# Opening of a Mamba-plus-FFN layer: order of the constants' transfers, of two small ScalarE operations and of the projections

### Which function is being tuned?

```python
xn = _layernorm(x, axis=-1)
# selective scan, N = 16 states, R = 128
xz = jnp.einsum('btd,rd->btr', xn, W_xproj)          # 160 columns: 128 + 16 + 16
delta_r, B_mat, C_mat = xz[..., :r], xz[..., r:r+n], xz[..., r+n:]
delta = jax.nn.softplus(jnp.einsum('btr,dr->btd', delta_r, W_dt) + b_dt)
A = -jnp.exp(A_log)
h = exp(delta * A) * h + delta * B * xn              # for every token, in order
attn = sum_n(h * C) + xn * D_param
# FFN with weights reduced to their sign
hidden = relu((xn @ sign(up_w).T) * up_scale)        # 8192 wide
ffn = (hidden @ sign(down_w).T) * down_scale * output_scale
x = x + attn + ffn
```

### What does the change do?

The loads of `wx` and `wdt` are issued by SyncE behind the four loads of `x`, each with a semaphore of its own. `cv` and `idb` are issued first on ScalarE, and have semaphores of their own too; the other seven constants follow and keep `s_cst`. The chain of the statistics now waits for `cv`, the first transposes for `idb`, the casts of `wx` and `wdt` on GpSimd for the load of each. The two ScalarE constants `negA` and `dsos` (three small instructions), made after the second normalisation before, are made after the sixteenth. The projections of a block of 128 tokens, which stood behind the block's last transposes in TensorE's list, stand two groups of transposes further on for blocks 0, 1 and 2; block 3's stay at the end.

```diff
--- before.py
+++ after.py
@@ -122,6 +122,7 @@
             return Sem(stk, nc, name)
 
         s_cst = sem("s_cst")
+        s_cv, s_idb, s_wx, s_wdt = sem("s_cv"), sem("s_idb"), sem("s_wx"), sem("s_wdt")
         s_x0 = [sem(f"s_x0{i}") for i in range(4)]
         s_pe, s_act, s_dve, s_pool = sem("s_pe"), sem("s_act"), sem("s_dve"), sem("s_pool")
         s_ld = [sem(f"s_ld{i}") for i in range(NLD + 11)]
@@ -173,14 +174,14 @@
 
         for ts in range(4):
             tk["x0", ts] = dma(x0(ts), x_d[ts * 128:(ts + 1) * 128, :], s_x0[ts])
+        tk["wx_ld"] = dma(wx_f, wx_d[:, :], s_wx)
+        tk["wdt_ld"] = dma(wdt_f, wdt_d[:, :], s_wdt)
 
         def const(to, of):
             return done(ACT.dma_start(to, of), s_cst, 16)
 
-        const(idb[:, :], idb_d[:, :])
-        const(cv_sb[:, :], cv_d[:, :])
-        const(wx_f, wx_d[:, :])
-        const(wdt_f, wdt_d[:, :])
+        tk["cv"] = done(ACT.dma_start(cv_sb[:, :], cv_d[:, :]), s_cv, 16)
+        tk["idb"] = done(ACT.dma_start(idb[:, :], idb_d[:, :]), s_idb, 16)
         const(negA[:, :], alog_d[:, :])
         const(bdt_sb[:, :], bdt_d[:, :])
         const(dpar_sb[:, :], dpar_d[:, :])
@@ -192,9 +193,12 @@
             name=nc.get_next_instruction_name(), act_func_set_id=6, ins=[], outs=[]))
 
         def make_constants():
-            need(POOL, tk["cst"])
+            need(POOL, tk["wx_ld"])
             tk["wx"] = done(POOL.tensor_copy(wx_sb[:, :], wx_f), s_pool)
+            need(POOL, tk["wdt_ld"])
             tk["wdt"] = done(POOL.tensor_copy(wdt_sb[:, :], wdt_f), s_pool)
+        def more_constants():
+            need(ACT, tk["cst"])
             t = done(ACT.activation(negA[:, :], negA[:, :], AF.Exp), s_act)
             need(ACT, t)
             done(ACT.mul(negA[:, :], negA[:, :], cv_sb[:, 2:3]), s_act)
@@ -300,7 +304,7 @@
                                                      accum_out=ln[:, c:c + 1]), s_act)
                     need(DVE, tk["x0", ts])
                     tk["sum0"] = done(DVE.reduce_sum(ln[:, 8 + c:9 + c], buf, axis=AX.X), s_dve)
-            need(ACT, tk["cst"], tk["junk"])
+            need(ACT, tk["cv"], tk["junk"])
             for fn in chain:
                 fn()
             for i in range(16):
@@ -312,7 +316,7 @@
                     s_act)
                 if i == 1:
                     make_constants()
-                need(PE, tk["xnt", 0, i], tk["cst"], past("ev0", i - 2))
+                need(PE, tk["xnt", 0, i], tk["idb"], past("ev0", i - 2))
                 for b in range(4):
                     o = (i % 2) * 512 + b * 128
                     ins = PE.transpose(ps_trs[i % 2][:, b * 128:(b + 1) * 128],
@@ -325,7 +329,11 @@
                 if g == 3:
                     need(SP, tk["ev0", i])
                     tk["xs", 0] = dma(scr_x[0, ts], xn[:, ts * 2048:(ts + 1) * 2048], s_xs)
-                    need(PE, tk["ev0", i], tk["wx"])
+                if i == 15:
+                    more_constants()
+
+                for ts in ([i // 4 - 1] if i % 4 == 1 and i > 4 else [3] if i == 15 else []):
+                    need(PE, tk["xT_ev", 0, ts], tk["wx"])
                     for lo, hi, o in ((128, 160, 512), (0, 128, 0)):
                         for c in range(NDC):
                             ins = PE.matmul(
```

### Where does the old version spend its time?

The page is one execution under the profiler, slowest core; times in us unless marked ns, Lnnn a source line. Parts: engine busy times, 40 slices in busy tenths (PEclk is TensorE's granted clock), DMA queues, the critical chain, the costliest instruction groups (busy, mean ns, idle before and its releaser), DMA issues.

```text
span 4347.6 us, 71720 instructions; the slowest of 8 cores (4325.6 to 4347.6 us)
## 1 busy us (share of the span) xinstructions
PE 3998.4 (92%) x20096; PEld 1938.8 (45%) x20096; DVE 3846.6 (88%) x3353; ACT 2615.5 (60%) x4677; POOL 3884.5 (89%) x3102
## 2 busy tenths in 40 slices
PE   3777777699999999999999999999999999999999
PEld 2333333244544445444544445444454445544444
DVE  3887787699999999999999999899999999999997
ACT  4997776666546665466546665466654765545543
POOL 2999897699989999899999999899999999999997
PEclk9999998899999999999999999999999999999999
DMA  6998999967888678877888778877788777886776
GB/s 197 293 276 221 273 301 310 289 168 191 212 222 221 167 190 218 234 196 174 204 244 203 186 181 208 242 191 185 182 231 224 186 184 196 216 212 146 171 188 169
DMA packets 620362, 924.12 MB, mean 213 GB/s; under 512 B 109216, under 2 KB 371648, under 8 KB 615360
## 3 DMA queue, kind: packets, MB, share of 16 engines
q1 hardware_dynamic: 553872, 681.97, 51.5%
q0 software_dynamic: 64512, 234.91, 29.0%
q10 hardware_dynamic: 1584, 2.65, 0.2%
HBM read 566.78 MB, written 117.70 MB: 157 GB/s over the span
## 4 chain that ended last, share of the span: by engine, by line
PE 40%; DVE 16%; DMA 15%; issue 13%; POOL 8%; ACT 4%; SPq 3%; DVEq 0%; ACTq 0%; POOLq 0%
PE ps_f L685 36%; DVE ps_h L539 13%; POOL Bu L524 6%; DMA acc<-w_t 6%; SPq L158 3%; DMA ld<-w 3%; PE ps_z L612 2%; POOL acc L594 2%; DVE w_t L573 1%; DMA wr<-scr_w 1%; DMA scr_z<-xz 1%; DMA scr_w<-wr 1%; ACT wr L642 1%; PE ps_m L427 1%; ACT ps_h L516 1%
## 5 line engine op out<-in xcount | busy, mean ns | idle before, releaser
L524 POOL TENSOR_TENSOR Bu<-u,bct 128x512 f32<-128x512 f32 x2048 | 2375.4, 1201 | 156.6 <-DVE ps_h L539 118.7
L539 DVE TENSOR_TENSOR_SCAN ps_h<-ps_h,st,Bu 128x512 f32<-128x512 f32 x1536 | 1903.3, 1276 | 97.7 <-POOL Bu L524 52.4
L685 PE MATMUL ps_f<-hid,wr 128*128 128x512 bf16 x8192 | 1860.6, 385 | 137.5 <-ACT st L550 63.2
L685 PE MATMUL ps_f<-xn,wr 128*128 128x512 bf16 x8192 | 1850.7, 383 | 147.1 <-ACT wr L642 62.4
L516 ACT ACTIVATE ps_h<-delta,negA 128x512 f32<-128x512 f32 x2048 | 1331.2, 682 | 510.0 <-DVE w_t L573 315.1
L685 PEld LDWEIGHTS ps_f<-xn,wr 128*128 128x128 fp8e4 x8192 | 792.6, 99 | 1144.8 <-issue 262.3
L685 PEld LDWEIGHTS ps_f<-hid,wr 128*128 128x128 fp8e4 x8192 | 804.6, 99 | 1100.8 <-issue 217.0
L573 DVE TENSOR_TENSOR w_t<-ps_h,bct 128x1024 f32<-128x1024 f32 x768 | 940.5, 1225 | 96.4 <-DMA acc<-w_t 13.4
L586 POOL TENSOR_TENSOR acc<-acc,w_t 128x1024 f32<-128x1024 f32 x320 | 753.0, 2353 | 21.3 <-DMA acc<-w_t 13.3
L539 DVE TENSOR_TENSOR_SCAN ps_h<-ps_h,Bu 128x512 f32<-128x512 f32 x512 | 603.1, 1217 | 129.1 <-POOL Bu L524 73.2
L550 ACT COPY st<-ps_h 128x2 f32<-128x2 f32 x768 | 119.3, 155 | 813.6 <-DVE w_t L573 540.3
(11 more groups left out here) (65 smaller groups left out, 1299.8 us busy)
## 6 DMA issues: line engine op xcount, KB each, us to landing
acc<-w_t POOLq DMA_DIRECT2D x448, 512.0 KB, 6.8
wr<-scr_w SPq DMA_DIRECT2D x896, 256.0 KB, 4.3
ld<-w SPq DMA_DIRECT2D x140, 512.0 KB, 9.2
ld<-x SPq DMA_DIRECT2D x99, 512.0 KB, 4.9
scr_w<-wr SPq DMA_DIRECT2D x128, 256.0 KB, 9.9
xz<-x SPq DMA_DIRECT2D x128, 256.0 KB, 7.1
scr_z<-xz SPq DMA_DIRECT2D x128, 256.0 KB, 5.6
zf<-scr_z SPq DMA_DIRECT2D x128, 256.0 KB, 5.4
```

Of the source, the lines that this page charges most:

```text
L524: tk["Bu", g] = done(POOL.tensor_tensor(Bu[:, b * TT:(b + 1) * TT], u_t[:, :], bct[:, n * TT:(n + 1) * TT], ALU.mult), s_pool)
L539: tk["scan", g] = done(DVE.tensor_tensor_scan(h, h, Bu[:, b * TT:(b + 1) * TT], first, ALU.mult, ALU.add), s_dve)
L685: ins = PE.matmul(ps_f[:, b * 512:(b + 1) * 512], W[:, i * 128:(i + 1) * 128], rhs, start=(i == 0 and (up or q == 0)), stop=(i == 15 and ( ...
```

### How long did it take before?

| | before |
|---|---|
| median of 3 runs, us | 4342.12 |
| lowest and highest of them, us | 4341.14, 4845.5 |
| the profiled execution, its own time, us | 4348.73 |
| span of its slowest core (core 7), us | 4347.6 |
| spans of the 8 cores, us | 4325.6 to 4347.6 |
| PE, DVE, ACT, POOL busy, share of the span | 92%, 88%, 60%, 89% |
| mean granted TensorE clock of the cores | 0.978 to 0.981 |

### Faster or slower?

The edit hardly moved the run time (-0.41%).

| | before | after |
|---|---|---|
| median of the runs counted, us | 4341.92 (9 runs) | 4327.28 (12 runs) |
| ratio after to before | | 0.9959, 95% interval 0.9943 to 0.9975 |
| the profiled execution: its time; span of its slowest core, us | 4348.73; 4347.6 | 4326.34; 4325.3 |
| mean of the 8 cores' spans in it, us | 4339.3 | 4313.9 |
| mean granted TensorE clock of the cores | 0.978 to 0.981 | 0.978 to 0.981 |

The kernel is faster by 0.41% (0.25 to 0.57%), which is 17.8 us (11 to 25), and stays within 2%. The two medians lie 14.6 us apart; the ratio is nearer to the means of the same runs, 4345.6 and 4327.5 us. Executions in which one die ran at a lower clock than usual are left out.

The account below looks back on a forecast made before the run. The opening was taken as held by the wait for idf, the first tile mainly by the weights' stream. 11.5 + 3 + 2 gave 16.5 us, taken as 14: 4342 - 14 = 4328 us, range 4319 to 4339.

Parts of the forecast that it names:

- stay within 2%: Whole kernel: time within 2% of before, chance 0.98; faster by over 2% 0.01, slower by over 2% 0.01.
- The projections and constants: Opening: projections moved two groups on partly overlap normalising, 1 us for each of three blocks, less about 1 us; 2 us.
- The wait for idf: Opening, before the statistics' chain: ScalarE's idle wait for idf goes once the statistics wait for cv; 11.5 us.
- the stretch of 39 to 47 us: Opening: DMA at 0.00 there, read as a sign that the opening wasn't limited by the bytes.
- x earlier without the other queue's traffic: Loads of x: without wx and wdt on the other queue x lands earlier, estimated at 3 us more.
- Nothing for wx behind x: Opening: wx lands about when normalising begins, its cast and projections needed only after six pieces; nothing counted.
- Loss downstream: After the opening: a small part of the 16.5 us may go in waits downstream, so 14 us taken.
- The argument for a full gain: First tile: held mainly by the weights' stream, its bytes unchanged, it starts after the opening and moves forward as a whole.
- The other way that was feared: First tile: prefetched weight blocks wait for wx and wdt, its stream absorbs the early start, reordered worse; 4346 us, no chance given.

### Why the time fell, and where the prediction was right and wrong

**The main cause.** The opening is the part up to ScalarE's copy of dr, the result of the last projection; nothing else is computed beside it. It waited for the last of eleven loads of constants, idf, a 64 KB identity matrix that TensorE first uses at 131 us. ScalarE idled 11.53 us for it on core 7, and on the mean of the cores 10.1 us more than after the change. With only the waits split, and the constants that need the late loads moved to the end of the list, the cores' spans fell by 13.6 us on the mean; with the whole change, measured in the same way on another chip, they fell by 23.3. The same order shows in the opening's end: 10.6 us earlier with the waits alone, 17.2 with the queue of wx and wdt changed as well, 21.8 with the projections moved too.

**The time.** 4328 us was forecast with a range of 4319 to 4339, a fall of 14 us. The median was 4327 us, inside the range; the fall is 17.8 us (11 to 25) by the ratio and 14.6 by the two medians. That it would stay within 2% held, and the fall is clear of the noise. That the number is so near is in part luck: the opening gave 21.8 us where 16.5 were added up, and nothing of it was lost, where 2.5 were written off. The time of the slowest core is too coarse to show either; the spans, 23.3 us less in one pair of kernels and 25.4 in the profiled executions, do.

**The terms.** On the mean of the cores the 21.8 us are 10.1 for the wait, 4.9 for x and 6.8 for the stretch from the first normalisation to the end of the opening. Counted were 11.5, 3 and 2.

**The projections and constants: the step that failed.** "1 us for each of three blocks, less about 1 us for the two constants", 2 us in all. The stretch shrank from 28.9 to 22.1 us, 6.8 us. The projections' place gave 5.6 of it: with the projections alone put back it was 27.7 us. The estimate took the projection's 3.68 us as given and asked only how much of it could be overlapped. But the last two of core 7 had taken 2.05 us already before, and the rows of one core don't show the whole: on other cores up to all four were slow. Moved, only the first is slow, on all cores. That made 2.6 us; what is left, 3 us, is the size of the estimated overlap. The constants cost nothing at the end either, since ScalarE waits there 3.35 us for the last projection; taken out of the middle they gave 0.6 to 1.2 us, where 1 us of cost was counted. But this is only their own length: put back in the middle of the changed kernel they bring 6.16 us of waiting for idf with them on the slowest core, since that load lands at 33 us and their place is reached at 27.

**The wait for idf: right.** 11.5 us were counted. It measured 11.0 on core 7 (11.53 to 0.50 us) and 10.1 on the mean of the cores. The forecast also read the stretch of 39 to 47 us, with the DMA engines at 0.00, as a sign that the opening wasn't limited by transfers. That holds only for that stretch. Ahead of it they were full, a share of 0.96 at 292 GB/s in this view of core 7 before:

```profile
3.00:36.00 33.00, 0.00 (x0) 0.00 (x0) 9.38 (x8) 10.48 (x17) 0.20 (x1) 1.00 0.96 292
```

Both waits of the opening, for x and for idf, were waits for transfers in this stretch, and the change took them away by order and not by moving fewer bytes.

**x earlier without the other queue's traffic: right in kind, too small.** 3 us were counted; the sums ended 4.4 us earlier on core 7, 4.9 on the mean of the cores, 5.7 when the changed kernel was run once more, and 5.9 when only the queue of wx and wdt was changed. The Trainium skill, page "DMA: Bandwidth & Descriptors", section "Queues, rings and completion order", says that each DMA engine takes turns between the queues that have work for it, packet by packet. The rows agree. Before, the four blocks of x were there at 8.3, 12.3, 19.4 and 25.0 us on core 7, and ScalarE's first four loads, with wx and wdt as the third and fourth, landed at 8.4, 12.4, 19.5 and 25.1: one load of each queue in turn, so that each of the last two blocks of x waited for a large load.

**Nothing for wx behind x: right.** GpSimd cast wx at 25.61 us, right behind its last step of the chain, and no projection waited for it.

**Loss downstream: wrong.** 2.5 us of 16.5 were written off for waits in the later stages. From the opening's end on nothing was lost. Made longer by idle squares of ScalarE, the opening ended 13.8 us later than before, and the cores' spans were 15.0 us longer than those of the kernel before on the same chip. With the waits alone it was 10.6 us earlier and 13.6 shorter, with only the projections put back 17.2 and 17.4, with the whole change 22.6 and 23.3. The one exception, the changed kernel with the two constants put back, 14.5 us earlier and 10.5 shorter, rests on a single run. The argument for a full gain held: the first tile is bound by a stream of fixed bytes that starts when the opening ends, and from its end to the end of the span all kernels took 3492 to 3494 us. The other way that was feared, a first tile that absorbs the early start and ends at 4346 us, didn't come about: its last weights were stored 25.4 us earlier. In the two profiled executions the gain is even larger there than at the opening's end (21.8). It was so again when the changed kernel was run once more (27.4 against 22.6), but with the same order and the longer opening it was absent (13.8 us later at the opening's end, 14.6 at the stream's). Whether it is this order's or chance isn't settled.

### What carries over to other kernels?

A semaphore shared by many small loads makes each user wait for the slowest of them; give what is needed first its own semaphore and the first place in its queue, and move the users of late loads down the lists of all engines, or the wait comes back there. In a stage that runs alone in front of a bound stream, a microsecond is a microsecond of the whole time, and can be looked for in the timeline directly. When matmul groups in such a stage have two durations, read them on several cores before an overlap is priced: another place in the list can make them shorter too.

### What did the runs show of the hardware?

The opening's projections, the same 32 matmuls, took 2.05 to 2.07 us or, mostly, 3.3 to 3.7 us (some 2.9 to 3.3), and groups of four transposes 0.38 or 0.59. Where VectorE's evictions made TensorE wait before each projection, it fell back to the long ones in the middle of the opening, also after short ones (the third and fourth, 3.38 and 3.29 us, on core 2 with the projections put back, with transposes of 0.38 us before them). Where the first three projections followed the transposes with no idle time, it stayed at the short ones from the second projection on, in all 32 cores' traces of the four kernels with that order. A short wait alone doesn't decide it: the last projection there waits 0.78 us for VectorE and takes 2.05 all the same. What in the new place keeps them short was not tested further. The granted clock of both kinds of stretch stands at 1.00 in the records, as these of the kernel before (slow) and of the changed one (fast) show:

```profile
47.00:53.00 6.00, 5.12 (x44) 4.45 (x45) 0.85 (x2) 1.70 (x3) 0.00 (x0) 1.00 0.22 87
```

```profile
40.00:48.00 8.00, 5.95 (x93) 5.04 (x90) 3.03 (x7) 4.07 (x7) 0.00 (x0) 1.00 0.34 138
```

So the column did not show this step, and only the durations did; the projections' ratio of 1.8 is near that of the clock's two levels, 1.2 and 2.4 GHz, the transposes' is 1.5. The Trainium skill, page "TensorE: Matmul & The Clock Gate", section "Part 1: The HAM clock gate (the "warmup" mystery)", says that the array runs at the lower level until it has been busy, and that a trace's clock events on this chip aren't always reliable; that the first projection is a long one on every core (3.01 us or more) agrees with the first, and the 1.00 in both stretches with the second, but no run here shows the clock itself in that stretch.

A small load on its own queue waited with the large ones of the other queue. idf, 64 KB, took 25.3 to 32.2 us from issue to landing on all cores and in every order tried, also when nothing large was queued before it. On core 7 of the changed kernel ScalarE's nine loads, 0.29 MB together, landed at 6.8, 10.1, 14.4, 17.9, 22.2, 25.9, 27.9, 29.6 and 33.5 us, and those of SyncE's queue, 1 MB and more each, at about 8.4, 12.5, 16.8, 20.7 (x), 24.4 (wx) and 27.1 (wdt): about one of each in turn, so that a load's place among the loads went with its wait, and not the bytes in front of it. No run changed the number of small loads; whether fewer of them would land earlier is open.

ScalarE's own time went into issuing too. With wx and wdt on its queue, issuing idf took 4.88 us on core 7, until 13.1 us, and its first instruction of another kind began at 10.6 to 13.8 us in the two kernels with that order; without them the same issue took 0.69 us and that instruction began at 6.1 to 7.9.
